# The last layer's last sixteen graphs through all eight experts

### What is the reference?

```
def _L3_ffn_ref(x, Wg, bg, W1, b1, W2, b2):      # x = layernorm of the rows
    gate_scores = x @ Wg + bg
    _, idx = jax.lax.top_k(gate_scores, 2)
    mask = jax.nn.one_hot(idx, E).sum(axis=-2)   # 1 for the two chosen experts
    h = jax.nn.gelu(jnp.einsum('td,edh->teh', xf, W1) + b1[None], approximate=False)
    y = jnp.einsum('teh,ehd->ted', h, W2) + b2[None]
    return jnp.einsum('ted,te->td', y, mf)

x = x + _L3_gnn_ref(_layernorm(x), adj, ...)
x = x + _L3_ffn_ref(_layernorm(x), ...)
```

### Which lines change?

The last layer has two routed sides of 24 and 24 graphs. The rows of its halves 6 and 7 (`DENSE`) are not scattered or gathered: they go through all eight experts in units of one expert and 512 rows, 32 units in all. A unit is two matmuls of 512 columns up to the hidden rows, two Gelu passes of 128x512, eight matmuls of 128 columns down, and four VectorE operations that add the result times the 0/1 choice to the sum. The choices are transposed and multiplied with the output biases on TensorE first. The sum is then stored as output. The numbers in `WINDOWS`, `RELOAD`, `PACE` and `FINISH` are new in all layers.

```
-SIDE = [..., [0, 0, 1, 1, 1, 2, 2, 2]]
+SIDE = [..., [0, 0, 0, 1, 1, 1, None, None]]
+DENSE = [n for n in range(HALVES) if SIDE[-1][n] is None]
...
-           [(5.246, 7.337), (7.659, 11.049), (11.365, 13.765)]]      # WINDOWS, last layer
+           [(5.909, 7.211), (8.734, 10.473)]]
+DENSE_WINDOWS = [(34.896, 35.706), (36.592, 37.646)]
-FINISH = [(31.978, 32.115), (33.252, 34.518), (34.442, 36.399), (34.991, 40.409), (40.794, 40.95), (41.266, 41.318), (42.422, 43.785), (46.308, 47.02)]
+FINISH = [(31.728, 33.16), (32.276, 35.094), (35.276, 36.638), (35.173, 36.824), (36.247, 37.347), (38.917, 42.733), (32.225, 36.655), (34.341, 40.488)]
...
+def copy_dense_act(a, S, T, R):                    # the residual rows, start of the sum
+    for u in T.us:
+        a.wait_ge(S["xw_new"], T.block[u])
+        a.activation(R.q[u], R.xw[u], ACT.Copy).then_inc(S["dense_x"], 1)
...
+def kept_bias_dve(v, S, T, R):
+    ...
+        v.tensor_tensor(R.q[u], R.q[u], R.ps[u], ALU.add).then_inc(S["dense_sum"], 1)
...
+        def dense_up(Z, i):                        # TensorE
+            u, e = Z.of(i)
+            if e == 0:
+                pe.wait_ge(S["fT"], Z.T.block[u])
+            for c in range(Z.NC):                  # NC = 2
+                if i:
+                    pe.wait_ge(S["dense_h"], Z.NC * (i - 1) + c + 1)
+                w = R.wall[:, e * Z.WB + c * P:e * Z.WB + (c + 1) * P]
+                pe.matmul(X.hid[c], w, R.tT[u], start=True, stop=True).then_inc(S["dense_h_ps"], 1)
+
+        def dense_down(Z, i):
+            u, e = Z.of(i)
+            pe.wait_ge(S["dense_h"], Z.NC * (i + 1))
+            if i >= 2:
+                pe.wait_ge(S["dense_y"], i - 1)
+            else:
+                pe.wait_ge(S["y"], self.streams[-1].qn)
+            for t in range(GB):
+                ts = slice(t * P, (t + 1) * P)
+                for c in range(Z.NC):
+                    at = e * Z.WB + Z.H + c * P
+                    last = pe.matmul(X.xy[i % 2][:, ts], self.dense_hidden(i, c)[:, ts], R.wall[:, at:at + P],
+                                     start=(c == 0), stop=(c == Z.NC - 1))
+            last.then_inc(S["dense_y_ps"], 1)
+
+        for Z in self.dense:
+            yield Z.start
+            dense_up(Z, Z.units[0])
+            for i in Z.units:
+                yield Z.due(i)
+                if i + 1 in Z.units:
+                    dense_up(Z, i + 1)
+                dense_down(Z, i)
...
+            for c in range(Z.NC):                  # ScalarE, dense_act
+                a.wait_ge(S["dense_h_ps"], Z.NC * i + c + 1)
+                at = e * Z.WB + Z.WC + c
+                a.activation(self.dense_hidden(i, c), X.hid[c], ACT.Gelu, bias=R.wall[:, at:at + 1]).then_inc(S["dense_h"], 1)
...
+                for t in range(GB):                # VectorE
+                    ts, j = slice(t * P, (t + 1) * P), u * GB + t
+                    last = v.scalar_tensor_tensor(R.q[u][:, ts], X.xy[i % 2][:, ts], R.gap8[:, j, e:e + 1], R.q[u][:, ts],
+                                                  ALU.mult, ALU.add)
+                last.then_inc(S["dense_y"], 1)
...
 class Finish(Mix):
     def pool(self, g):
+        if self.T.dense:
+            return
...
     def act(self, a):
+        if T.dense:
+            for n, u in enumerate(T.us):
+                a.wait_ge(S["dense_y"], E * (UG * DENSE.index(T.n) + n + 1))
+                a.dma_start(block_rows(R.out_dram, T.dram(u)), R.q[u]).then_inc(S["dense_out"], 16)
+            return
```

More of the change, by code:

```diff
@@ L44 @@
 TOPK = [2, 1, 2, 2]
-SIDE = [[0, 0, 1, 1, 1, 2, 2, 2], [0, 0, 1, 1, 1, 2, 2, 2], [0, 0, 1, 1, 1, 2, 2, 2], [0, 0, 1, 1, 1, 2, 2, 2]]
-SIDES = [max(side) + 1 for side in SIDE]
+SIDE = [[0, 0, 1, 1, 1, 2, 2, 2], [0, 0, 1, 1, 1, 2, 2, 2], [0, 0, 1, 1, 1, 2, 2, 2], [0, 0, 0, 1, 1, 1, None, None]]
+SIDES = [max(s for s in side if s is not None) + 1 for side in SIDE]
+ROUTED = sum(s is not None for side in SIDE for s in side)
+DENSE = [n for n in range(HALVES) if SIDE[-1][n] is None]
 STREAM = np.cumsum([0] + SIDES).tolist()
-FIRST = [[side.index(s) for s in range(max(side) + 1)] for side in SIDE]
-LAST = [[HALVES - 1 - side[::-1].index(s) for s in range(max(side) + 1)] for side in SIDE]
-SIDE_TOKENS = [[side.count(s) * HG * P for s in range(max(side) + 1)] for side in SIDE]
+FIRST = [[side.index(s) for s in range(n)] for n, side in zip(SIDES, SIDE)]
+LAST = [[HALVES - 1 - side[::-1].index(s) for s in range(n)] for n, side in zip(SIDES, SIDE)]
+SIDE_TOKENS = [[side.count(s) * HG * P for s in range(n)] for n, side in zip(SIDES, SIDE)]
 RS = max(max(t) for t in SIDE_TOKENS) + P
@@ L117, in __init__ @@
         self.old = h >= 2
+        self.dense = self.side is None
     def at(self, x):
@@ L285, in route_transpose_pe @@
     if T.h:
-        pe.wait_ge(S["ranks_read"], T.half - 1)
+        pe.wait_ge(S["ranks_read"], min(T.half - 1, ROUTED))
     if T.h + 1 < LAYERS * HALVES and (T.h + 1) // HALVES == 3:
@@ L404, in route_choose_dve @@
             yield from done(v.scalar_tensor_tensor(V.logit2, V.pos[0], -BIGGEST, V.logit, ALU.mult, ALU.add))
+    if T.dense:
+        v.tensor_tensor(V.gap8, V.pos[0], V.pos[1], ALU.add).then_inc(S["kept"], 1)
+        return
     if T.n == 0:
@@ L512, in block_rows @@
     return ap[block:block + 1, :, :].rearrange("b p c -> p (b c)")
-WINDOWS = [[(5.436, 7.101), (7.426, 9.182), (10.782, 12.097)],
-           [(5.217, 7.573), (7.816, 9.016), (10.244, 12.211)],
-           [(5.052, 7.542), (7.633, 9.927), (9.964, 12.503)],
-           [(5.246, 7.337), (7.659, 11.049), (11.365, 13.765)]]
-RELOAD = [12.529, 12.731, 13.246]
-KNOTS = np.arange(-1.75, 3.51, 0.25)
-PACE = [[-0.442, -0.647, -0.522, -0.529, -0.632, -0.275, -0.094, -0.083, -0.093, -0.274, -0.001, -0.073, -0.104, 0.101, 0.044, -0.072, -0.107, 0.119, 0.238, 0.502, 7.101, 10.145],
[3 rows of a table removed]
-FINISH = [(31.978, 32.115), (33.252, 34.518), (34.442, 36.399), (34.991, 40.409), (40.794, 40.95), (41.266, 41.318), (42.422, 43.785), (46.308, 47.02)]
+WINDOWS = [[(5.264, 7.006), (7.321, 9.204), (10.676, 12.182)],
+           [(5.208, 7.568), (7.875, 9.083), (10.244, 12.354)],
+           [(5.047, 7.689), (7.765, 9.949), (10.024, 12.68)],
+           [(5.909, 7.211), (8.734, 10.473)]]
+RELOAD = [12.819, 12.487, 12.734]
+KNOTS = np.arange(-1.75, 3.51, 0.25)
+PACE = [[-1.013, -0.821, -0.574, -0.772, 0.1, -0.129, -0.172, -0.099, -0.145, -0.317, -0.026, -0.097, -0.164, -0.076, -0.022, -0.099, -0.139, 0.037, 0.143, 0.365, 4.764, 7.943],
[3 rows of a table added]
+DENSE_WINDOWS = [(34.896, 35.706), (36.592, 37.646)]
+FINISH = [(31.728, 33.16), (32.276, 35.094), (35.276, 36.638), (35.173, 36.824), (36.247, 37.347), (38.917, 42.733), (32.225, 36.655), (34.341, 40.488)]
 def load_x(s, S, T, R):
@@ L555, in loads_sync @@
         load_adj(s, S, T, R)
-    else:
+    elif not T.dense:
         yield FINISH[T.n][0] - 0.05
@@ L583, in residual_dve @@
     v.wait_ge(S["send_ready_back"], min(T.half - 2, LAYERS * HALVES))
+    if LAYERS * HALVES - len(DENSE) <= T.h - 2 < LAYERS * HALVES:
+        v.wait_ge(S["dense_x"], UG * (T.h - 1 - LAYERS * HALVES + len(DENSE)))
     chain = R.chains[min(T.k, LAYERS - 1)]
@@ L610, in residual_dve, with kept_transpose_pe, kept_copies_act, kept_bias_pe @@
     v.wait_ge(S["y_used"], T.last)
+def copy_dense_act(a, S, T, R):
+    for u in T.us:
+        a.wait_ge(S["xw_new"], T.block[u])
+        a.activation(R.q[u], R.xw[u], ACT.Copy).then_inc(S["dense_x"], 1)
+def kept_transpose_pe(pe, S, T, R):
+    pe.wait_ge(S["kept"], DENSE.index(T.n) + 1)
+    for u in T.us:
+        for g in range(GB):
+            last = pe.transpose(R.ps[u][0:E, g * P:(g + 1) * P], R.gap8[:, u * GB + g, :], R.ident)
+        last.then_inc(S["keptT_ps"], 1)
+def kept_copies_act(a, S, T, R):
+    for n, u in enumerate(T.us):
+        a.wait_ge(S["keptT_ps"], UG * DENSE.index(T.n) + n + 1)
+        a.activation(R.pr[u][0:E, :], R.ps[u][0:E, :], ACT.Copy).then_inc(S["keptT"], 1)
+def kept_bias_pe(pe, S, T, R):
+    for n, u in enumerate(T.us):
+        pe.wait_ge(S["keptT"], UG * DENSE.index(T.n) + n + 1)
+        for g in range(GB):
+            c = slice(g * P, (g + 1) * P)
+            last = pe.matmul(R.ps[u][:, c], R.pr[u][0:E, c], R.b2_rows, start=True, stop=True)
+        last.then_inc(S["kept_b_ps"], 1)
+def kept_bias_dve(v, S, T, R):
+    for n, u in enumerate(T.us):
+        no = UG * DENSE.index(T.n) + n + 1
+        v.wait_ge(S["dense_x"], no)
+        v.wait_ge(S["kept_b_ps"], no)
+        v.tensor_tensor(R.q[u], R.q[u], R.ps[u], ALU.add).then_inc(S["dense_sum"], 1)
 def transpose_pe(pe, S, T, R, src, ready, out):
@@ L824, in due, with __init__, of @@
         return self.start + 0.01 + (self.end - self.start - 0.04) * (n - self.t0) / self.n
+class Dense:
+    def __init__(self, n):
+        self.T, self.nth = Half(HALVES * (LAYERS - 1) + n), DENSE.index(n)
+        self.units = range(self.nth * UG * E, (self.nth + 1) * UG * E)
```

(79 more changed lines are left out.)

### What does the profiler show before the change?

The page is one execution under the profiler, slowest core; times in us unless marked ns, Lnnn a source line. Parts: engine busy times, 40 slices in busy tenths (PEclk is TensorE's granted clock), DMA queues, the critical chain, the costliest instruction groups (busy, mean ns, idle before and its releaser), DMA issues.

```text
span 1869.2 us, 42595 instructions
## 1 busy us (share of the span) xinstructions
PE 1513.4 (81%) x11949; PEld 1400.8 (75%) x11949; DVE 1279.1 (68%) x5188; ACT 1141.3 (61%) x3470; POOL 1123.5 (60%) x1044
## 2 busy tenths in 40 slices
PE   3666689899859997999789799899799868687940
PEld 2455589799749986889789699899799868586830
DVE  4888876775674467776869788477577868765431
ACT  2455577677747675776657577576578757564620
POOL 2146642764477037756678788733755577777746
PEclk8778799999979998999789899899899979789975
DMA  4411231332234237332243633432433363455632
GB/s 124 136 50 63 80 113 53 114 114 77 92 107 127 81 102 213 116 108 82 89 121 108 207 118 106 132 116 80 129 111 113 107 186 111 121 152 174 174 121 89
DMA packets 253848, 215.77 MB, mean 115 GB/s; under 512 B 38441, under 2 KB 207026, under 8 KB 253618
## 3 DMA queue, kind: packets, MB, share of 16 engines
q1 hardware_dynamic: 213426, 133.29, 23.9%
q0 software_dynamic: 28672, 58.78, 10.3%
q10 hardware_dynamic: 11520, 20.98, 3.0%
HBM read 119.85 MB, written 93.06 MB: 114 GB/s over the span
## 4 chain that ended last, share of the span: by engine, by line
PE 45%; POOL 22%; issue 10%; DVE 10%; ACT 7%; DMA 3%; SPq 1%; ACTq 1%; DVEq 0%; POOLq 0%
PE hid L897 15%; PE xy L909 14%; POOL routed_rows L482 11%; POOL sb_yin L500 10%; PE ps L652 7%; ACT sb_x_hT L944 2%; PE xy L887 2%; DVE sb_stats L219 2%; ACT sb_pr L681 2%; PE ps L637 2%; PE ps L628 1%; DMA sb_yin<-expert_rows,sb_slot_y 1%; PE ps L300 1%; DVE sb_xn L246 1%; POOL sb_yin L1387 1%
## 5 line engine op out<-in xcount | busy, mean ns | idle before, releaser
L944 ACT ACTIVATE sb_x_hT<-hid,sb_wall 128x128 f32<-128x128 f32 x1830 | 532.3, 380 | 324.0 <-PE hid L897 319.1
L482 POOL DMA_INDIRECT routed_rows<-sb_send,sb_slot x448 | 462.8, 1033 | 314.7 <-DVE sb_slot L471 184.0
L500 POOL DMA_INDIRECT sb_yin<-expert_rows,sb_slot_y x448 | 451.0, 1007 | 229.2 <-issue 134.1
L909 PE MATMUL xy<-sb_wall,sb_x_hT 128*128 x3660 | 515.5, 281 | 32.8 <-ACT sb_x_hT L944 19.4
L897 PE MATMUL hid<-sb_x_xT,sb_x_w 128*128 128x128 f32 x3660 | 517.5, 283 | 16.9 <-ACT sb_x_xT L937 8.5
L909 PEld LDWEIGHTS xy<-sb_wall,sb_x_hT 128*128 128x128 f32 x3660 | 456.3, 194 | 54.9 <-issue 53.9
L897 PEld LDWEIGHTS hid<-sb_x_xT,sb_x_w 128*128 128x128 f32 x3660 | 469.7, 198 | 25.8 <-ACT sb_x_xT L937 12.2
L970 DVE COPY sb_x_w<-sb_wall 128x512 f32 (+1 forms) x532 | 231.5, 441 | 323.1 <-PE hid L897 293.4
L977 DVE TENSOR_TENSOR sb_x_y<-xy,sb_b 128x128 f32<-128x128 f32 x532 | 117.7, 281 | 75.6 <-PE xy L909 73.9
L628 PE MATMUL ps<-sb_const,sb_xn 128*128 128x128 f32 x384 | 62.9, 313 | 93.8 <-DVE sb_xn L246 85.4
L887 PE MATMUL xy<-sb_const,sb_x_row 128*128 128x128 f32 x532 | 88.9, 293 | 52.7 <-DMA sb_x_row<-routed_rows 44.6
(11 more groups left out here) (246 smaller groups left out, 2466.5 us busy)
## 6 DMA issues: line engine op xcount, KB each, us to landing
sb_x_row<-routed_rows SPq DMA_DIRECT2D x532, 64.0 KB
expert_rows<-sb_x_y SPq DMA_DIRECT2D x124, 256.0 KB, 2.6
sb_adj<-adj SPq DMA_DIRECT2D x64, 256.0 KB, 3.3
residual<-sb_xw ACTq DMA_DIRECT2D x64, 256.0 KB
sb_xin<-residual SPq DMA_DIRECT2D x64, 256.0 KB, 3.5
sb_wall<-F_w SPq DMA_DIRECT2D x48, 256.0 KB
routed_rows<-sb_pad SPq DMA_DIRECT2D x120, 64.0 KB, 1.6
routed_rows<-sb_send,sb_slot POOLq DMA_INDIRECT x448
```

The costliest lines, as they stand in the source:

```text
L482: g.indirect_dma_start(R.xbuf[T.side], bass.IndirectOffsetOnAxis(ap=R.slot[:, c, n:n + 1], axis=0), R.send[u][:, j, :], None).then_inc(S[f ...
L500: g.indirect_dma_start(y[:, j, c, :], None, R.ybuf[k % 2][side][0:TILES[k][side] * P, :], bass.IndirectOffsetOnAxis(ap=R.slot_y[:, c, n:n ...
L909: last = pe.matmul(y, X.hT[n % 2][:, c * P:(c + 1) * P], R.wall[:, bass.ds(e * Y.WB + (Y.H + c * P), P)], start=(c == 0), stop=(c == Y.NC ...
L944: last = a.activation(X.hT[n % 2][:, cs], X.hid[n % 2][:, cs], func, bias=R.wall[:, bass.ds(e * Y.WB + (Y.WC + c), 1)])
```

### How long did it take before?

| | before |
|---|---|
| median of 3 runs | 1875.83 us |
| profiled execution, its own time | 1871.06 us |
| its span in the profile | 1869.2 us |
| TensorE matmul busy | 1513.4 us (81%) |
| VectorE busy | 1279.1 us (68%) |
| ScalarE busy | 1141.3 us (61%) |
| GpSimd busy | 1123.5 us (60%) |

### What was expected?

TensorE's last stream, then its dense units, were to set the end: stream end 1,734 us, plus 109 us of units, 3 handoffs, 1 last sum, 6 store, span 1,853; median 6.6 above, 1,860 us, between 1,830 and 1,893.

### Faster or slower?

| | before | after |
|---|---|---|
| median of 20 runs each | 1873.71 us | 1880.43 us |
| range of the runs | 1866.38 to 1879.91 us | 1873.17 to 1885.28 us |
| span of the profiled execution | 1869.2 us | 1876.1 us |
| TensorE matmul busy | 1513.4 us (81%) | 1598.1 us (85%) |
| GpSimd busy | 1123.5 us (60%) | 1044.2 us (56%) |

A forecast was written before the change was run, and what follows sets the result against it.

The forecast's parts named there:

- The price of the dense work: On TensorE after the last stream: 32 units of sixteen 128x128 matmuls, 3.4 us a unit, 109 us in all.
- The row of before that it priced from: A row inside the last stream before, read as four 128-column matmuls in 0.85 us on TensorE.
- The forecast's pessimistic price: Dense matmuls on TensorE run only at the stream's pace, 0.255 us each, 130 us in all; part of the 1,901 us case.
- The start of the last stream: On TensorE: needs only half 5's scatters, ending at 1,656.9 us before, so it starts at 1,664 us instead of 1,725.9 us.
- the way to the other side: Stream-pace dense matmuls, and a 20 us longer first stream holding half 0's gathers before half 5's scatters: 1,901 us; slower, chance 0.23.
- The length of the last stream: On TensorE: the old 70 us for 55 tiles, so the stream ends at 1,734 us.
- the forecast's span of 1,853 us: Predicted end of the profiled execution; the median was put 6.6 us above it, giving 1,860 us.
- the finishing gathers: On GpSimd after the last stream: 80 us or so with half 2's, running beside the dense work and off the path.

### Why was the prediction wrong?

**The main cause.** The change swaps 114 us of the end's path for 123 us. It took away 48.7 us ahead of the last stream and 65.3 us of gathers behind it; in their place stand 112.9 us of dense matmuls, at 3.5 us for each of the 32 units, and a last stream that is 10 us longer; 2 us less at the very end. That is 6.9 us more in the profiles, and 6.7 us in the medians (1880.43 against 1873.71 us). The forecast took 127 us away and put 112 us in their place. The difference lies in the last stream: the first stream, now 55 tiles instead of 39, delayed the routing of the rows that the last stream needs, so that it began 13 us later than the forecast, and it took 10 us longer.

**The price of the dense work came out right, but by luck.** The forecast took four 128-column matmuls at 0.85 us, 109 us for all units and 3 us for handoffs; the trace has 112.9 us, with TensorE busy throughout at a granted clock of 1.00. The row of before that it priced from was misread twice. Its x4 counts records, and a float32 matmul leaves two, so it shows two matmuls and not four: in the page of before, the up matmuls of the streams (L897) have twice as many records as there are Gelu passes (L944), of which there is one for each matmul.

```profile
L944 ACT ACTIVATE sb_x_hT<-hid,sb_wall 128x128 f32<-128x128 f32 x1830 | 532.3, 380 | 324.0 <-PE hid L897 319.1
...
L897 PE MATMUL hid<-sb_x_xT,sb_x_w 128*128 128x128 f32 x3660 | 517.5, 283 | 16.9 <-ACT sb_x_xT L937 8.5
```

And the row lies where TensorE was granted half its clock. The chain of before shows four records in 0.85 us there, and in 0.45 us later in the same stream; the windows around the two have granted clocks of 0.50 and 1.00:

```profile
1731.95 0.85 PE hid L897 x4
...
1756.46 0.45 PE hid L897 x4
```

```profile
1728.00:1733.00 5.00, 4.92 (x22) 4.63 (x23) 0.63 (x3) 1.89 (x6) 3.78 (x5) 0.50 0.56 160
1750.00:1775.00 25.00, 23.91 (x190) 21.77 (x189) 13.91 (x48) 15.92 (x48) 19.10 (x20) 1.00 0.62 178
```

Two matmuls in 0.45 us make 3.6 us for a unit and 115 us for all, near the measured 3.5 us; the two misreadings cancel. With only one of them put right the sum would have been 218 or 58 us.

Two matmuls of 512 columns took 1.72 us and eight of 128 columns 1.78 us, the same work. The Trainium skill (Perfetto Trace Analysis, section Matmuls) says that larger matmuls are more efficient than smaller ones where possible; the trace agrees, by 3% here. The forecast's pessimistic price, the stream's own pace of 0.255 us for a matmul, did not come: the dense units wait for no rows and no copied weights.

**The start of the last stream was the step that failed.** The forecast kept the time at which half 5's scatters ended before, 1,656.9 us, and so put the start at 1,664 us. It was 1677.2 us. On engines with one fixed program the 16 more tiles of the first stream stand between the attention, gate and routing of the following halves: half 4's slots (the places of its rows in the experts' buffers) came at 1602.1 instead of 1584.4 us and half 5's at 1642.7 instead of 1634.3 us, though the run had been 10 us ahead. From half 3's first scatter to half 5's it took 111.4 us, and 110.1 to 110.4 us in the profiles of three variants that leave out or move only later work, against 86.5 us before. With sides of 16 and 32 graphs and nothing else moved, this stretch took 88.6 us, the slots came at 1581.4 and 1619.5 us and the stream started at 1656.3 us; the kernel took 1882.6 us all the same, as the 16 tiles were then in the last stream. The forecast had named this delay as the way to the other side, but as 20 us through half 0's gathers. That road is the smaller one: with those gathers put behind half 5's scatters the stream started at 1671.7 us, 5.5 us earlier, and the kernel took 1874.7 us, no slower than before within its interval, though that interval overlaps the one of the change.

**The length of the last stream was mis-sized.** It was carried over at 70 us and took 80.1 us. The matmuls of other work that the chain shows inside it come to 9.1 us: bias matmuls of the two dense halves (3.71 and 1.98 us), half 7's gate (0.87 and 1.69 us), which before was done ahead of the last stream, and the transposes of the choices (0.87 us). The first eight bias matmuls cost 3.71 us and the last eight 1.98 us, as TensorE was granted half its clock when the stream began. With the bias part left out the stream took 75.4 us; that the kernel gained by it (1878.1 us) is not shown beyond the noise. With both corrections, 13 and 10 us, the forecast's span of 1,853 us becomes the measured 1876 us; the median lies 4.3 us above that span, where the forecast took 6.6 us.

**The gathers left the path only just.** The forecast let the finishing gathers run beside the dense work and counted them no more. The last one was issued by 1863.3 us, 7 us before the last dense matmul ended: VectorE's add of half 1's rows stands among the dense sums, and GpSimd waited 85.6 us for it. With half of the dense units left out, 56 us of TensorE, the kernel still took 1870.9 us (one run), and 1858.9 us with that add put ahead of the dense sums and half 2's gathers ahead of half 3's. Taking work off TensorE alone wins little here.

**What stays open.** Until half 3's scatters the changed kernel was 10 us ahead of before in the profiled executions. A part of this lead recurs: from the first scatter of half 4 in the third layer to that of half 0 in the last, the six profiles of the changed kernel and its variants take 229.6 to 232.8 us, the one of before 236.5 us. The rest was there at the start of that stretch and differs between executions (1143.9 to 1150.9 us, against 1151.6 us before). The new order of the first three layers, put into the kernel before by itself, took 240.9 us for the stretch and made the kernel slower (1893.4 us), so the lead cannot be credited to those numbers alone; which part of the change gives it was not tested.

### What carries over to other kernels?

When work is taken off the path's end, price not only what replaces it but what the freed stage now starts from: a time read from the trace of before holds only if the work woven in front of it keeps its length. Where every engine runs one fixed order, more tiles in an early stage can delay the routing of later ones; here 16 tiles, some 20 us of TensorE, delayed it by 21 to 23 us. Before a row is used as a price, find out how many operations its records stand for and at which clock they ran. And look for the second path: leaving out half of the new work shows whether that work alone is the limit.

### What was not expected of the hardware?

In both kernels TensorE had half its clock when the last stream began. Before, it had idled for 9.0 us, and the granted clock was 0.50 from 1728 to 1733 us and 1.00 from 1740 us on. After, it had idled for 10.6 us. The windows of after (PE, PEld, DVE, ACT and POOL busy, granted clock, DMA share, GB/s) start where half 7's attention ran nearly alone:

```profile
1650.00:1675.00 25.00, 12.19 (x62) 10.70 (x60) 14.11 (x52) 9.96 (x32) 19.21 (x20) 0.63 0.23 76
1675.00:1700.00 25.00, 20.88 (x120) 19.21 (x121) 8.17 (x35) 11.51 (x31) 12.48 (x14) 0.69 0.48 137
1700.00:1725.00 25.00, 23.94 (x199) 22.46 (x198) 14.16 (x56) 15.38 (x45) 0.00 (x0) 1.00 0.38 112
```

From 1675 to 1700 us, where the last stream began, the mean clock was 0.69: it was 0.50 up to 1690 us and 0.98 from there to 1700 us. The first eight bias matmuls (16 records) took 3.71 us at the lower clock, and the other eight 1.98 us at 1.00.
